# Attention results stored unscaled by head rows, the softmax sums inverted at the end and multiplied in from memory

**Profiler page.** One profiled execution on the slowest core, in us unless ns is written; L12 is line 12 of the kernel. 1 busy time (PEld: TensorE's weight loads), 2 busy tenths in 40 slices (PEclk: granted clock), 3 DMA queues, 4 the chain that ended last, 5 costly groups with the idle time before them and its releaser, 6 DMA issues. The chain is left out here.

```text
span 1829.1 us, 41773 instructions
## 1 busy us (share of the span) xinstructions
PE 1465.7 (80%) x12524; PEld 785.4 (43%) x12525; DVE 1149.4 (63%) x2815; ACT 911.3 (50%) x1478; POOL 653.7 (36%) x1056
## 2 busy tenths in 40 slices
PE   4479999999999658887475999999999986588872
PEld 2223333333332537776332333333333335387761
DVE  7578888888873772222295888888788828622223
ACT  2326767676767213222242376767676762233323
POOL 3312222222222117777542121212222223277774
PEclk9659999999999758999766699999999996599996
DMA  5941110111110101111368011111111001011115
GB/s 160 310 150 46 36 52 27 53 31 48 38 41 1 35 13 44 45 46 43 88 219 275 20 42 40 40 40 40 46 33 52 27 1 41 15 47 46 46 43 155
DMA packets 132245, 117.71 MB, mean 64 GB/s; under 512 B 19601, under 2 KB 127313, under 8 KB 131921
## 3 DMA queue, kind: packets, MB, share of 16 engines
q1 hardware_dynamic: 122128, 97.67, 17.7%
q0 software_dynamic: 9216, 18.89, 3.7%
q10 hardware_dynamic: 832, 0.33, 0.1%
HBM read 62.56 MB, written 53.48 MB: 63 GB/s over the span
## 5 line engine op out<-in xcount | busy, mean ns | idle before, releaser
L886 DVE TENSOR_REDUCE ab_ways<-ab_ring 128x1 f32<-128x512 f32 (+2 forms) x576 | 364.8, 686 | 84.8 <-PE ab_ring L734 34.8
L886 DVE TENSOR_REDUCE aa_ways<-aa_ring 128x1 f32<-128x512 f32 (+2 forms) x576 | 364.9, 686 | 84.5 <-PE aa_ring L734 34.7
L700 ACT ACTIVATE aa_prob<-aa_st 128x1024 f32<-128x1024 f32 (+3 forms) x384 | 293.4, 809 | 97.6 <-PE aa_st L801 94.2
L700 ACT ACTIVATE ab_prob<-ab_st 128x1024 f32<-128x1024 f32 (+3 forms) x384 | 293.4, 809 | 96.5 <-PE ab_st L801 93.0
L660 POOL TENSOR_SCALAR_AFFINE_SELECT ab_prob<-ab_prob 128x512 f32<-128x512 f32 x128 | 81.2, 634 | 351.1 <-ACT ab_prob L700 351.1
L660 POOL TENSOR_SCALAR_AFFINE_SELECT aa_prob<-aa_prob 128x512 f32<-128x512 f32 x128 | 81.2, 634 | 350.3 <-ACT aa_prob L700 350.3
L821 PE MATMUL aa_pv<-aa_prob,v 128*32 128x512 f32 (+3 forms) x1536 | 164.3, 500 | 1.2 <-POOL aa_prob L660 1.0
L821 PE MATMUL ab_pv<-ab_prob,v 128*32 128x512 f32 (+3 forms) x1536 | 164.3, 500 | 1.2 <-POOL ab_prob L660 1.0
L797 PE MATMUL ab_st<-qL,kL 48*128 48x512 bf16 (+3 forms) x768 | 134.6, 330 | 6.0 <-ACT ab_turned_o L683 4.4
L797 PE MATMUL aa_st<-qL,kL 48*128 48x512 bf16 (+3 forms) x768 | 134.4, 330 | 5.9 <-ACT aa_turned_o L683 4.4
L801 PE MATMUL ab_st<-qS,kS 48*128 48x512 bf16 (+3 forms) x768 | 132.9, 326 | 0.0
(11 more groups left out here) (333 smaller groups left out, 2667.3 us busy)
## 6 DMA issues: line engine op xcount, KB each, us to landing
qL<-qL_parts SPq DMA_DIRECT2D x128, 96.0 KB
kL<-kL_parts SPq DMA_DIRECT2D x128, 96.0 KB
qS<-qS_parts SPq DMA_DIRECT2D x128, 48.0 KB
kS<-kS_parts SPq DMA_DIRECT2D x128, 48.0 KB
w<-in_w SPq DMA_DIRECT2D x2, 2048.0 KB, 12.1
xn_rows<-xn SPq DMA_DIRECT2D x8, 512.0 KB, 3.2
pb_y<-expert_rows SPq DMA_DIRECT2D x16, 256.0 KB, 3.4
close_y<-expert_rows SPq DMA_DIRECT2D x16, 256.0 KB, 5.2
```

What stands on the lines that cost most here:

```text
L700: nc.scalar.activation(prob[u % PBUF][:, ROWG * x:ROWG * (x + 1), 0:n], st[bank][:, :, 0:n], ACT.Exp, scale=SCALE).then_inc(st_free, 1)
L886: nc.vector.tensor_reduce(dst, src, AX.X, ALU.max).then_inc(ring_free, 1)
```

**Old kernel.**

| what | value |
|---|---|
| time, median of 3 | 1831.07 us (1829.21 to 1831.89) |
| profiled execution | 1830.78 us, span 1829.1 us, mean granted TensorE clock 0.897 |
| TensorE busy | 1465.7 us, 80% |
| VectorE busy | 1149.4 us, 63% |
| ScalarE busy | 911.3 us, 50% |
| GpSimd busy | 653.7 us, 36% |
| HBM read, written | 62.56 MB, 53.48 MB |

**Computes.**

```python
scores = einsum('bhqd,bhkd->bhqk', q, k) / sqrt(8)
attn = softmax(where(causal, scores, -inf), axis=-1)
ctx = einsum('bhqk,bhkd->bhqd', attn, v)             # 8 columns for each head
ctx = ctx.transpose(0, 2, 1, 3).reshape(B, S, 128)
x = x + ctx @ wo                                     # and a bias in layer b
x = x + experts(layernorm(x))                        # top 2 of 8 experts, picked by a router
```

**Change tried.** The halves are no longer turned within attention. ScalarE copies each half of `pv` into one of two `oT` tiles, and a DMA stores it, unscaled and with its rows of sums, to `attention_rows` in memory. In the last group the sums of the first three sequences are read back, inverted on VectorE, and written to `attention_sums`; then rows and inverses (each inverse repeated over the 8 rows of its head) are read into `xnT` and `xn`, and VectorE multiplies them. The fourth sequence follows within `close_attention`, with GpSimd multiplying. `close_attention` neither gathers nor turns, and multiplies straight from `xnT`. The order of scores, maxima, products and copies is the one that `plan()` gave before, written out.

```diff
+BODY = (
+    "scores maxima scores product maxima",
+    "scores turn1 scores product copy maxima",
+    "scores scores maxima product maxima",
+    "scores scores maxima product",
+    "scores scores maxima product maxima",
+    "scores scores maxima product copy maxima",
+    "scores scores product maxima turn0",
+    "scores maxima scores product maxima",
+    "scores scores maxima product maxima",
+    "scores scores product maxima",
+    "scores maxima scores product",
+    "scores maxima scores product",
+)
...
-USES = ("scores", "turn", "out")
+assert sum(what == "maxima" for items in ORDER for what, *_ in items) == len(STEPS)
...
+class Results:
+    def __init__(self, nc, ctx, tag, k):
+        sem = lambda n: ctx.enter_context(nc.semaphore(f"{tag}_{n}"))
+        self.nc, self.o_dram, self.r_dram = nc, k["o_dram"], k["r_dram"]
+        self.cT, self.spread, self.sums, self.inverse = k["cT"], k["spread"], k["sums"], k["inverse"]
+        self.o_copied, self.stored, self.inverted = sem("o_copied"), sem("o_stored"), sem("inverted")
+        self.sums_in, self.inverse_out = sem("sums_in"), sem("inverse_out")
+        self.rows_in = sem("rows_in")
+        self.scaled = sem("o_scaled")
+    def store(self, sp, oT, g, c):
+        sp.wait_ge(self.o_copied, 2 * g + c + 1)
+        dst = bass.AP(self.o_dram.tensor, g * (P * S) + c * CH, [[S, P], [1, CH]])
+        sp.dma_start(dst, oT[:]).then_inc(self.stored, 16)
+    def fetch_sums(self, sp, b):
+        sp.wait_ge(self.stored, 16 * 2 * (H // HG) * (b + 1))
+        src = bass.AP(self.o_dram.tensor, (b * H * VW + HD) * S, [[VW * S, H], [P, S // P], [1, P]])
+        sp.dma_start(self.sums[:, b, :], src).then_inc(self.sums_in, 16)
+    def invert(self, dve, first, end):
+        dve.wait_ge(self.sums_in, 16 * end)
+        self.nc.vector.reciprocal(self.inverse[:, first:end, :], self.sums[:, first:end, :]).then_inc(self.inverted, end - first)
+    def put_inverse(self, sp, b):
+        sp.wait_ge(self.inverted, b + 1)
+        sp.dma_start(bass.AP(self.r_dram.tensor, b * H * S, [[P, P], [1, P]]), self.inverse[:, b, :]
+                     ).then_inc(self.inverse_out, 16)
+    def fetch_rows(self, sp, b):
+        sp.dma_start(self.cT[:, b * S:(b + 1) * S], bass.AP(self.o_dram.tensor, b * H * VW * S, [[VW * S, H], [S, HD], [1, S]])
+                     ).then_inc(self.rows_in, 16)
+    def fetch_inverse(self, sp, b, put):
+        sp.wait_ge(self.inverse_out, 16 * put)
+        sp.dma_start(self.spread[:, b * S:(b + 1) * S], bass.AP(self.r_dram.tensor, b * H * S, [[S, H], [0, HD], [1, S]])
+                     ).then_inc(self.rows_in, 16)
+    def scale(self, eng, engine, n):
+        eng.wait_ge(self.rows_in, 32 * (B - 1 if n < 2 * (B - 1) else B))
+        cols = slice(n * CH, (n + 1) * CH)
+        engine.tensor_tensor(self.cT[:, cols], self.cT[:, cols], self.spread[:, cols], ALU.mult).then_inc(self.scaled, 1)
...
-        oT = sb("oT", [P, CH], F32)
-        turned_o = [sb(f"turned_o{i}", [P, 4, HG, VW], F32) for i in range(2)]
-        rec = [sb(f"rec{i}", [P, 4, HG], F32) for i in range(2)]
+        oT = [sb(f"oT{i}", [P, CH], F32) for i in range(2)]
...
+            def step(g, par, first, last, half_done=lambda: None):
+                sp.wait_ge(st_free, use_base(g) + use_at("turn", 1, last) + 1)
                 send(par, 1)
-                if last:
-                    return
-                sp.wait_ge(st_free, base + use_at("turn", 0, first, last) + 1)
-                send(1 - par, 0)
+                if not first:
+                    results.store(sp, oT[1], g - 1, 1)
+                half_done()
+                results.store(sp, oT[0], g, 0)
+                if not last:
...
+            step(GROUPS - 1, 1, False, True, sums)
+            for b in range(B - 1):
+                results.put_inverse(sp, b)
+            for b in range(B - 1):
+                results.fetch_rows(sp, b)
+                results.fetch_inverse(sp, b, B - 1)
+            results.store(sp, oT[1], GROUPS - 1, 1)
...
+            def copy_out(g, c, first):
                 act.wait_ge(pv_done, NU * g + LAST[c] + 1)
-                nc.scalar.activation(oT[:], pv[:], ACT.Copy).then_inc(o_copied, 1)
+                if not first:
+                    act.wait_ge(results.stored, 16 * (2 * g + (1 if c else -1)))
...
-            def copy_turned(g, c, at, bank, early):
-                act.wait_ge(st_ready, at + 1)
-                if not early:
-                    act.wait_ge(normed, 2 * g + c - 1)
-                nc.scalar.activation(turned_o[c][:].rearrange("p i h w -> p (i h w)"), st[bank][:, 0, :],
-                                     ACT.Copy).then_inc(st_free, 1)
...
-            def turn_out(g, c, at, bank):
-                st_wait(at)
-                pe.wait_ge(o_copied, 2 * g + c + 1)
-                for i in range(4):
-                    last = nc.tensor.transpose(st[bank][:, 0, i * P:(i + 1) * P], oT[:, i * P:(i + 1) * P], k["ident"][:])
-                last.then_inc(st_ready, 1)
             def scores(par, u, s, at, bank):
...
-            def norm_out(g, c, at):
-                dve.wait_ge(st_free, at + 1)
-                o = turned_o[c]
-                nc.vector.reciprocal(rec[c][:], o[:, :, :, HD]).then_inc(rec_done, 1)
-                dve.wait_ge(rec_done, 2 * g + c + 1)
-                dst = ctx_sb[:, g, 4 * c:4 * c + 4, :]
-                nc.vector.tensor_tensor(dst.rearrange("p i (h d) -> p i h d", d=HD), o[:, :, :, 0:HD],
-                                        rec[c][:].unsqueeze(3).broadcast_to([P, 4, HG, HD]),
-                                        ALU.mult).then_inc(normed, 1)
...
+                    results.invert(dve, 0, B - 1)
+                    for n in range(2 * (B - 1)):
+                        results.scale(dve, nc.vector, n)
...
-                    pe.wait_ge(gathered, n + 1)
+                    pe.wait_ge(results.scaled, n + 1)
                     if n >= 2:
-                        pe.wait_ge(copied, n - 1)
+                        pe.wait_ge(added, n - 1)
                     for i in range(4):
-                        last = nc.tensor.transpose(t_bank[n % 2][:, i * P:(i + 1) * P], rows[n % 2][:, i, :],
-                                                   ident[:])
-                    last.then_inc(turned, 1)
-                if 0 <= n - 1 < N:
-                    m = n - 1
-                    pe.wait_ge(copied, m + 1)
-                    if m >= 2:
-                        pe.wait_ge(added, m - 1)
-                    for i in range(4):
-                        last = nc.tensor.matmul(o_bank[m % 2][:, i * P:(i + 1) * P], cT[m % 2][:, i * P:(i + 1) * P],
+                        t = 4 * n + i
+                        last = nc.tensor.matmul(o_bank[n % 2][:, i * P:(i + 1) * P], results.cT[:, t * P:(t + 1) * P],
                                                 wo, start=True, stop=True)
                     last.then_inc(made, 1)
+                if 0 <= n - 1 < N:
+                    norm.turn(pe, n - 1)
...
-            for n in range(N + 2):
-                if n < N:
-                    if n >= 2:
-                        act.wait_ge(turned, n - 1)
-                    seq, half = divmod(n, S // CH)
-                    groups = ctx_sb[:, seq * (H // HG):(seq + 1) * (H // HG), 4 * half:4 * half + 4, :]
-                    nc.scalar.activation(rows[n % 2][:].rearrange("p k (g w) -> p k g w", w=HG * HD),
-                                         groups.rearrange("p g k w -> p k g w"), ACT.Copy).then_inc(gathered, 1)
-                if 0 <= n - 2 < N:
-                    norm.copy(act, n - 2)
-                if n < N:
-                    act.wait_ge(turned, n + 1)
-                    if n >= 2:
-                        act.wait_ge(made, n - 1)
-                    nc.scalar.activation(cT[n % 2][:], t_bank[n % 2][:], ACT.Copy).then_inc(copied, 1)
+            for n in range(N):
+                norm.copy(act, n)
...
+                if n == 3:
+                    for last in (N - 2, N - 1):
+                        results.scale(pool, nc.gpsimd, last)
...
+                if n == 1:
+                    results.invert(dve, B - 1, B)
...
+            results.fetch_sums(sp, B - 1)
+            results.put_inverse(sp, B - 1)
+            results.fetch_rows(sp, B - 1)
+            results.fetch_inverse(sp, B - 1, B)
...
-        by_group = xnT[:].rearrange("p (g t w) -> p g t w", g=GROUPS, t=QB)
+        o_dram = nc.dram_tensor("attention_rows", (GROUPS, P, S), F32).ap()
+        r_dram = nc.dram_tensor("attention_sums", (B, H, S), F32).ap()
+        sums, inverse = sb("sums", [P, B, P]), sb("inverse", [P, B, P])
```

More of the change, by code:

```diff
@@ L97 @@
 assert BANKS % RING == 0
-def plan():
[L103 to L123, removed]
+BODY = (
[12 more added lines that the diff above has]
+)
@@ new lines, in plan @@
+def plan():
+    order, step = [], 0
+    for u, body in enumerate(BODY):
+        items, pair, w = [], 0, (u - LAG) % NU
```

(137 more changed lines are left out.)

8 lines of the change are left out of this document (3 added, 5 removed).

**Forecast.** The prediction took TensorE as the limit in the attention loop: 54 us gained there, less 8 us lost after attention in both layers, makes 46 us less, so 1785 us, range 1767 to 1807.

**Effect.** Run time went down by 2.9%.

The changed kernel takes 1777.76 us (median of 4, 1776.93 to 1778.90) against 1830.80 us for the kernel before in the same rounds: 53.0 us less, ratio 0.9711, 95% interval 0.9695 to 0.9728. The span of the profiled execution fell from 1829.1 to 1775.9 us.

The account below looks back on a forecast made before the run.

Parts of the forecast that it names:

- TensorE's part: Attention loop: transposes and the wait behind them leave TensorE, 1.7 us for each of 32 groups, 54 us gained.
- the seam: Stretch after attention in each layer: transfers and multiplications outlast attention, partly offset by removed work; 4 us lost per layer, 8 in all.
- TensorE's own time: Attention loop: the transposes turning a group's result leave TensorE, gaining 1.4 us for each group.
- the wait behind the turn: Attention loop: scores behind a turn no longer wait for ScalarE's copy of it, gaining 0.3 us for each group.
- These engines have slack, so I count nothing for them: Attention loop: removing ScalarE's copies (8.4 us in the window) and VectorE's scaling was counted as no gain.
- The stores hidden: Attention loop: stores of 512 KB for each group were expected to cost nothing, transfers taking 14% of the queues' time.
- transfers and multiplications past attention's end: After attention: six transfers (18 to 19 us), then six VectorE multiplications, end about 11 us past the old end.
- a credit of 7 us: Closing stage: transposes, gathering copies and pipeline filling no longer needed, some 7 us set against the loss after attention.
- The strongest way to the other side: Attention gains only 10 us through waits for VectorE and ScalarE; queued transfers cost 12 us per layer: 1845 us; slower 0.04.

**Why the prediction was right, and which of its steps were wrong.**

The forecast was 46 us less, 1785 us in a range of 1767 to 1807; the kernel took 1777.76 us, 53.0 us less. The direction and the range held, and the main mechanism was the one named. That the sum came within 7 us of the measured gain is partly luck: VectorE's part, 26 us, was left out; against that TensorE's part was put 10 us too high and the seam was charged 7 us too little.

**Main cause: shown.** The turn of each finished half (four transposes on TensorE, a copy on ScalarE, a reciprocal and a multiplication on VectorE) left attention's loop, and it had cost time on two engines. Attention's products, from the first to the last of a layer, took 34.8 us less for each layer, 69.6 us for both; the seam behind attention took 15.1 us of that back. With the four transposes put back alone on TensorE, the changed kernel took 1815.03 us, and each layer's products 18.7 us more. With VectorE's reciprocal and multiplication taken out of the kernel before, that kernel took 1803.16 us, and each layer's products 13.0 us less. Of the 34.8 us these are 54% and 37%. The other 3.1 us are found only by subtraction, as if the parts simply added up. They would be the extra use of a score bank, which TensorE hands to ScalarE and waits to get back; that is not shown. ScalarE's copy by itself, put back alone, cost 0.3 to 1.1 us of a layer's products (the kernel took 1778.16 us).

**TensorE's own time** was put at 1.4 us for each group and the wait behind the turn at 0.3 us, 54 us in all. The mechanism was right and the size somewhat high: 1.17 us and, by subtraction, 0.19 us for each group, 43 to 44 us in all. Part of the excess is in the reading: the 56 transposes of the window are those of seven groups and not of 6.5, so 9.2 us are 1.3 us for each, and a group took 29.8 us rather than 30.8.

**"These engines have slack, so I count nothing for them"** is the step that failed, for VectorE. It was busy 161 of 200 us, and the step took the rest for slack everywhere. In part of each group VectorE reduces the row maxima back to back (eight in 4.87 us) while TensorE waits for one of three banks; there VectorE sets the pace, and both scalings stood in such stretches. TensorE's waits of 0.15 and 0.26 us behind them were gone without the scaling. Taking them away was worth 26 us (13.0 us for each layer, 0.81 us for each group) out of 53. Put back at their old places in the changed kernel they brought it to 1799.08 us; put into two regular idle times of VectorE, of 0.91 and 0.87 us, they left it at 1776.73 us although VectorE was then busier, 177 of 200 us. For ScalarE the step was right.

The Trainium skill, page "Perfetto Trace Analysis", section "Optimization Strategy", says that the most contended engine can change from one regime of a kernel to the next. The runs agree, and on a shorter scale: within each group of 28 to 30 us VectorE set the pace where its scalings stood and not in its waits.

**The stores hidden**: right. ScalarE's copy into `oT` idled 5.1 us in 200 us of attention, all of it for TensorE's products, none for a store.

**The seam**, charged 4 us for each layer, cost 7.6 and 7.5 us. The mechanism was the one named: six transfers in line that land after attention's end (the last at 566.3 us, 5.3 us after ScalarE's last copy), then six multiplications (3.7 us). Up to the first residual addition of the closing stage the forecast was close: that addition came 3.2 us later than before in layer a and 2.7 us in layer b, counted from the last product. The forecast had made its 4 us of 11 us for transfers and multiplications past attention's end, less a credit of 7 us for the transposes, copies and pipeline filling that leave the closing stage. Without the reads of the rows the kernel took 1760.48 us, and the first addition came 9.3 us earlier in layer a and 8.0 in layer b. That is the price of the reads with the multiplications behind them, 17 us for both layers; against the kernel before it leaves a credit of 6.1 and 5.3 us. Both terms were 1 to 3 us too high, and the errors nearly cancel.

What the charge left out came later. The eight additions spanned 42.8 us in layer a where they had spanned 38.4 us, 4.4 us more (4.8 us in layer b), where the forecast had put nothing. Without the reads their span stayed at 42.9 us, so these 4.4 us are no echo of the wait for the transfers.

The trace names what fills them, without a run that isolates it. 2.0 us are two VectorE instructions that take 1.17 and 1.18 us instead of 0.17 us, while GpSimd multiplies the last two chunks. 2.2 us more are waits of VectorE for the router's logits: 0.7 us in each of the last four steps between additions, where before only one step had such a wait, of 0.53 us. The last 0.2 us come with the reciprocal of the fourth sequence's sums. TensorE makes the logits at a granted clock of 0.50 there, where the kernel before had 0.72. In the kernel before, the one step that waited is one whose transposes and logits took 1.12 and 1.72 us, as all do after the change; the other steps with logits, at 0.66 and 0.96 to 1.11 us, had no such wait. After the change the first step with logits has none either; the reciprocal stands ahead of it. That ties these waits to the clock in the rows of one execution; no run changed the clock alone.

The strongest way to the other side, in which TensorE's freed time turns into waits for VectorE's ring, did not come: VectorE lost its two scalings (1.07 us for each group) together with TensorE's transposes, and the group went from 29.8 to 27.6 us.

**What to carry to other kernels.**

An engine that is busy 80% of a loop can be the limit in a part of each turn of it: look at where an instruction stands, whether the instructions behind it run back to back or behind a wait, before its time is counted as free or as gain. Here side work placed into an engine's regular wait cost next to nothing; the same work ahead of a back-to-back run cost 0.75 of its 1.07 us for each group. Work moved out of a loop comes back at the seam: count there the transfers in line, the first one that the next stage needs, what the helper engine will collide with, and whether the next stage itself runs as it did before.

**What the hardware showed that was not expected.**

In the closing stage of layer a after the change, GpSimd and VectorE side by side (timeline, both engines):
```profile
591.89 2.48 POOL L574 TENSOR_TENSOR xnT<-xnT,xn 128x512 f32<-128x512 f32 x2 [2.78 <-DMA xn<-attention_sums]
...
592.01 1.17 DVE L213 TENSOR_SCALAR oa_bits<-oa_v 128x4 int32<-128x4 int32 x1
593.09 0.16 DVE L1036 MAX8 top<-oa_logits 128x8 f32<-128x8 f32 x1
593.21 1.18 DVE L216 TENSOR_SCALAR oa_rstd<-oa_bits 128x4 int32<-128x4 int32 x1
594.31 0.16 DVE L1036 MAX8 top<-oa_logits 128x8 f32<-128x8 f32 x1
```
VectorE's two small instructions on 4 columns take 0.17 us each in the other chunks of this layer. Here each ends with one of GpSimd's two multiplications of 1.24 us, at about 593.1 and 594.4 us; the MAX8 between them takes its usual 0.16 us. The Trainium skill, page "SBUF — State Buffer", section "Who interferes with whom", states that VectorE's tensor-scalar instructions can take a port pair that GpSimd also uses, and that the later one blocks until the first is done. The trace agrees, 1.17 us beside 0.17 us. What decides is the overlap and not the instruction. In the kernel with VectorE's scaling back in its gaps, GpSimd's multiplications began two instructions later in VectorE's chain, and the next two were held up instead:
```profile
591.40 2.48 POOL L574 TENSOR_TENSOR xnT<-xnT,xn 128x512 f32<-128x512 f32 x2 [3.28 <-DMA xn<-attention_sums]
591.43 1.26 DVE L222 TENSOR_TENSOR oa_w<-oa_rstd 128x4 f32<-128x4 f32 x1
592.72 1.18 DVE L225 SCALAR_TENSOR_TENSOR oa_w<-oa_w,oa_v 128x4 f32<-128x4 f32 x1
```
There the two tensor-scalar instructions took 0.16 us each. In layer b after the change the first of the two began 0.61 us behind GpSimd's multiplication and took 0.68 us, about what was left of it. No run took the multiplications away from GpSimd, so their price in the whole time was not measured by itself.

TensorE's granted clock lay at 0.50 through the closing stage after the change. There it fell while TensorE waited for the transfers (0.92 from 560 to 562 us, then 0.50). Without the reads of the rows it fell all the same, at about 567 us, in an idle time of 4.65 us between TensorE's first multiplications and its first transposes. In both it stayed at 0.50, whereas in the kernel before it came back to 1.00 within the stage (from 617 to 621 and from 633 to 637 us). What keeps it down after the change stays open.
